# Denominator sums and the product of a head's outputs with their reciprocal, on ScalarE tile by tile instead of on VectorE

## The edit

The reduction and the product are issued by ScalarE, each as four operations, one for each query tile: DEN ahead of the four exponentials of the second period, as a copy with an accumulated sum; FIN between the first and the second exponential of the third period, as a multiplication by a per-row scale. The reciprocal stays on VectorE, two score copies later in its list. ScalarE's loop now has a body of 16 heads instead of two. At the end of the stage ScalarE does the last head's DEN, OC and FIN.

```diff
@@ -533,8 +533,8 @@
         PAIRS = KT // 2
         HEADS = NG * H
         PE_STEPS = "M2 M3 AV0 M4 AV1 N0 N1 FOLD".split()
-        DVE_STEPS = "D0 BIAS FIN DEN D1 INV D2 D3 D4".split()
-        ACT_STEPS = "E0 E1 OC E2 E3".split()
+        DVE_STEPS = "D0 BIAS D1 D2 D3 INV D4".split()
+        ACT_STEPS = "DEN E0 FIN E1 OC E2 E3".split()
 
         assert NM % RING == 1 and all(sum(w) * BANK == NK for w in WIDTH)
 
@@ -552,6 +552,7 @@
         bias = [sb(f"bias{i}", [P, 1], F32, xs) for i in range(2)]
         e_sum = [sb(f"e_sum{i}", [P, TG, NE], F32, xs) for i in range(2)]
         den = sb("den", [P, TG], F32, xs)
+        den_parts = sb("den_parts", [P, TG, NE], F32, xs)
         rden = sb("rden", [P, TG], F32, xs)
         oT = sb("oT", [P, TG, P], F32, xs)
         fold = sb("fold", [P, HD], F32, xs)
@@ -810,23 +811,10 @@
                     nc.vector.tensor_scalar(m_rest[par][:], m_part[par][:], LN255, None, ALU.add, ALU.min,
                                             accum_out=bias[par][:]).then_inc(s_b, 1)
 
-                def denominators(i, b):
-                    dve.wait_ge(s_eu, exped(i * TG + TG - 1, NE - 1))
-                    ge(dve, s_rd, i)
-                    nc.vector.tensor_reduce(den[:], e_sum[b][:], AX.X, ALU.add).then_inc(s_den, 1)
-
                 def invert(i):
                     dve.wait_ge(s_den, i + 1)
                     ge(dve, s_fin, i)
                     nc.vector.reciprocal(rden[:], den[:]).then_inc(s_rd, 1)
-
-                def finish(i, g, h):
-                    if h == 0:
-                        ge(dve, s_as, g * 16)
-                    dve.wait_ge(s_of, i + 1)
-                    dve.wait_ge(s_rd, i + 1)
-                    nc.vector.tensor_tensor(att_g[:, :, h * HD:(h + 1) * HD], pO[:, :, 0:HD],
-                                            rden[:].unsqueeze(2).to_broadcast([P, TG, HD]), ALU.mult).then_inc(s_fin, 1)
 
                 def period(g, h, t):
                     par, hp, i = t % 2, h % 2, g * H + h
@@ -840,13 +828,8 @@
                                 copy_scores(u + 1, int(x[1]), b, t1)
                         elif x == "BIAS":
                             make_bias(u, par)
-                        elif t == 1 and exists(i - 1) and x != "FIN":
-                            if x == "DEN":
-                                denominators(i - 1, 1 - hp)
-                            elif x == "INV":
-                                invert(i - 1)
-                        elif t == 2 and exists(i - 1) and x == "FIN":
-                            finish(i - 1, g, (h - 1) % H)
+                        elif t == 1 and exists(i - 1):
+                            invert(i - 1)
                 for i in range(2):
                     nc.vector.memset(q_op[i][:].bitcast(F32), 0.0).then_inc(s_pad, 1)
                 for g in range(CG):
@@ -865,9 +848,7 @@
                 for h in range(H):
                     for t in range(TG):
                         period(NG - 1, h, t)
-                denominators(HEADS - 1, 1)
                 invert(HEADS - 1)
-                finish(HEADS - 1, NG - 1, H - 1)
 
             @block.scalar
             def _(act):
@@ -883,25 +864,49 @@
                                          bias=bias[par][:], scale=-1.0,
                                          accum_out=e_sum[hp][:, t, j:j + 1]).then_inc(s_eu, 1)
 
+                def denominators(i, b):
+                    act.wait_ge(s_eu, exped(i * TG + TG - 1, NE - 1))
+                    ge(act, s_rd, i)
+                    for t in range(TG):
+                        last = nc.scalar.activation(den_parts[:, t, :], e_sum[b][:, t, :], ACT.Copy,
+                                                    accum_out=den[:, t:t + 1])
+                    last.then_inc(s_den, 1)
+
+                def finish(i, g, h):
+                    if h == 0:
+                        ge(act, s_as, g * 16)
+                    act.wait_ge(s_of, i + 1)
+                    act.wait_ge(s_rd, i + 1)
+                    for t in range(TG):
+                        last = nc.scalar.mul(att_g[:, t, h * HD:(h + 1) * HD], pO[:, t, 0:HD], rden[:, t:t + 1])
+                    last.then_inc(s_fin, 1)
+
                 def copy_products(i):
                     act.wait_ge(s_av, i * TG + TG)
                     ge(act, s_of, i)
                     nc.scalar.copy(oT[:], pO[:]).then_inc(s_oc, 1)
 
-                def period(i, hp, t):
+                def period(g, h, t):
+                    hp, i = h % 2, g * H + h
                     for x in ACT_STEPS:
                         if x[0] == "E":
                             exponential(i * TG + t, i, hp, t, int(x[1]))
-                        elif t == 1 and exists(i - 1):
+                        elif t == 1 and exists(i - 1) and x == "DEN":
+                            denominators(i - 1, 1 - hp)
+                        elif t == 1 and exists(i - 1) and x == "OC":
                             copy_products(i - 1)
-                for hp in range(2):
+                        elif t == 2 and exists(i - 1) and x == "FIN":
+                            finish(i - 1, g, (h - 1) % H)
+                for h in range(H):
                     for t in range(TG):
-                        period(hp, hp, t)
-                with act.Fori(1, HEADS // 2) as pair:
-                    for hp in range(2):
+                        period(0, h, t)
+                with act.Fori(1, NG) as g:
+                    for h in range(H):
                         for t in range(TG):
-                            period(pair * 2 + hp, hp, t)
+                            period(g, h, t)
+                denominators(HEADS - 1, 1)
                 copy_products(HEADS - 1)
+                finish(HEADS - 1, NG - 1, H - 1)
         xs.close()
```

## The computation

```python
def _L0_xattn_ref(x, cond, Wq, bq, Wkv, bkv, Wp, bp):
    ...
    attn = jnp.einsum('bhqd,bhkd->bhqk', q, k)
    attn = jax.nn.softmax(attn.astype(jnp.float32), axis=-1)
    attn = _fq_unsigned(attn, axis=-1)      # to 256 steps of the row's maximum
    out = jnp.einsum('bhqk,bhkd->bhqd', attn, v)
    ...
    return out @ Wp + bp
```

## Where the time went without the edit

| what | number |
|---|---|
| median of 3 runs | 6581.19 us |
| profiled execution: its own time, span | 6572.37 us, 6570.9 us |
| busy: PE, DVE, ACT, POOL | 4523.2, 5686.5, 4572.5, 4505.6 us |
| L803 DVE score copies, x2560 | 4780.3 us busy, 44.4 us idle before them |
| L882 ACT exponentials of 128x2048, x2048 | 1992 ns each; 493.5 us idle before them, for m_rest (the bias) |
| L882 ACT accumulator read-out | 188 ns each |
| L889 ACT COPY of 128x512, x128 | 585 ns each; 232.8 us idle before them, for PE pO |
| L828 DVE product (stretch 1500 to 5000 us) | 225 ns each |
| L816 DVE reduction (same stretch) | 165 ns each |

### Profiler output for the unedited kernel

One profiled execution on the slowest core, in us unless ns is written; L12 is line 12 of the kernel. 1 busy time (PEld: TensorE's weight loads), 2 busy tenths in 40 slices (PEclk: granted clock), 3 DMA queues, 4 the chain that ended last, 5 costly groups with the idle time before them and its releaser, 6 DMA issues. The chain is left out here.

```text
span 6570.9 us, 141175 instructions
## 1 busy us (share of the span) xinstructions
PE 4523.2 (69%) x48970; PEld 2144.1 (33%) x49686; DVE 5686.5 (87%) x7938; ACT 4572.5 (70%) x4949; POOL 4505.6 (69%) x3196
## 2 busy tenths in 40 slices
PE   6736666666666666666666666666666645769999
PEld 3412222222222222222222222222222233454555
DVE  7579999999999999999999999999999955873222
ACT  3328888888888888888888888888888843331111
POOL 1238888888888888888888888888888833420000
PEclk9769999999999999999999999999999977989999
DMA  3137677677677677677777777766766740010000
GB/s 118 51 76 140 139 140 143 138 140 142 139 141 142 135 144 141 139 142 139 141 139 141 141 137 140 144 137 140 142 139 140 138 105 4 0 35 4 6 6 10
DMA packets 2231911, 735.21 MB, mean 112 GB/s; under 512 B 2175779, under 2 KB 2209412, under 8 KB 2225573
## 3 DMA queue, kind: packets, MB, share of 16 engines
q1 hardware_dynamic: 2196261, 576.08, 42.2%
q0 software_dynamic: 35456, 157.33, 13.2%
HBM read 168.97 MB, written 27.26 MB: 30 GB/s over the span
## 5 line engine op out<-in xcount | busy, mean ns | idle before, releaser
L803 DVE TENSOR_SCALAR_CACHE_REDUCE scores<-ring,step 128x2048 f32<-128x2048 f32 (+2 forms) x2560 | 4780.3, 1918 | 44.4 <-PE ring L730 28.0
L882 ACT ACTIVATE n_op<-scores,bias 128x2048 uint8<-128x2048 f32 x2048 | 4075.1, 1992 | 493.5 <-DVE m_rest L810 493.5
L678 POOL CAST nT<-pairs 128x2048 f16<-128x2048 uint8 x2048 | 3791.3, 1890 | 561.0 <-DMA pairs<-n_op 536.7
L730 PE MATMUL ring<-x_all,q_op 128*128 128x512 bf16 x7746 | 2153.7, 386 | 863.2 <-DVE scores L803 773.1
L730 PEld LDWEIGHTS ring<-x_all,q_op 128*128 128x128 bf16 x8192 | 683.0, 98 | 2021.1 <-DVE scores L803 1330.1
L727 PE MATMUL ring<-x_all,q_op 128*128 128x512 bf16 x1793 | 572.9, 390 | 808.0 <-DVE scores L803 780.3
L742 PE MATMUL pO<-nT,v_op 128*32 128x128 f16 x32768 | 660.1, 224 | 20.6 <-POOL nT L678 20.6
L742 PEld LDWEIGHTS pO<-nT,v_op 128*32 128x32 f16 x32768 | 478.5, 98 | 467.1 <-issue 359.2
L727 PEld LDWEIGHTS ring<-x_all,q_op 128*128 128x128 bf16 x2048 | 116.7, 97 | 1035.6 <-DVE scores L803 1028.3
L882 ACT ACTIVATION_READ_ACCUMULATOR n_op<-scores,bias 128x1 f32 x2048 | 384.7, 188 | 0.0
L1637 DVE TENSOR_TENSOR h_up<-h_gate,pUp 128x512 f32<-128x512 f32 x112 | 76.9, 687 | 298.2 <-ACT h_gate L1626 298.2
(11 more groups left out here) (194 smaller groups left out, 3293.2 us busy)
## 6 DMA issues: line engine op xcount, KB each, us to landing
x_all<-keys_transposed POOLq DMA_DIRECT2D x128, 768.0 KB, 8.4
v_st<-value_integers POOLq DMA_DIRECT2D x128, 256.0 KB, 3.5
pairs<-n_op SPq DMA_TRANSPOSE x2048, 2.8
keys_transposed<-kT_s POOLq DMA_DIRECT2D x32, 384.0 KB, 3.5
x_all<-in_x SPq DMA_DIRECT2D x2, 4096.0 KB, 14.9
cT<-in_ctx_T SPq DMA_DIRECT2D x32, 256.0 KB, 3.0
q_op<-queries_transposed POOLq DMA_DIRECT2D x384, 16.0 KB, 8.4
value_integers<-v_int SPq DMA_DIRECT2D x1, 4096.0 KB, 12.2
```

What stands on the lines that cost most here:

```text
L678: nc.gpsimd.tensor_copy(nT[par][:, j * EK:(j + 1) * EK, :].rearrange("p (a c) b -> p a c b", c=2), src).then_inc(s_un, 1)
L730: mm = nc.tensor.matmul(slot(t, j)[:, n * BANK:(n + 1) * BANK], q_op[b][:, t * P:(t + 1) * P], k_op[b][:, at + n * BANK:at + (n + 1) * BAN ...
L803: nc.vector.tensor_scalar(score[t % 2][:, at:at + width * BANK], slot(t, j)[:, 0:width * BANK], step[b][:, t:t + 1], None, ALU.mult, ALU.m ...
L882: nc.scalar.activation(n_op[par][:, j * EW:(j + 1) * EW], score[par][:, j * EW:(j + 1) * EW], ACT.Exp, bias=bias[par][:], scale=-1.0, accu ...
```

## Forecast, written ahead of the run

The prediction took VectorE to set the pace in the attention stage: 6581 us, less 54 us taken off VectorE, plus 9 us for TensorE's later value product, gives 6536 us, range 6510 to 6585.

## On the chip

The kernel now needs 0.53% less time.

The changed kernel takes 6543.19 us, the median of 12 runs (6504.03 to 6569.80); the kernel before, run beside it, 6569.89 us, also of 12 (6560.78 to 6591.67). The ratio is 0.9947 with a 95% interval of 0.9928 to 0.9967, so about 35 us less, 22 to 47 us; the two medians alone stand 27 us apart. The forecast was 45 us less.

The account below looks back on a forecast made before the run.

Parts of the forecast that it names:

- VectorE sets the pace, so its time comes back in full: Attention stage: score copies run almost without a gap; time off VectorE returns in full unless a later ScalarE result starves it.
- The two operations cost VectorE 0.42 us a head, 54 us in all: VectorE, per head: denominators' reduction about 0.1 us of pace, final product 0.32 us; times 128 heads, 54 us.
- ScalarE has room: Per head, four copies (1.0 to 1.2 us) fit a 1.72 us bias wait; multiplications (0.6 to 1.0) repaid at the next.
- TensorE's value product waits for the product and takes 5 to 10 us of the gain: TensorE's value product moves about half a microsecond, ring fills behind have about that slack; 5 to 10 us allowed.
- The other side, slower by 90 us with ScalarE operations of 0.45 us each: Late product delays both later ring fills, stalling about 1.1 us a head, giving 6670 us; slower by over 0.3%: 0.12.

## Looking back

### Why the prediction was right in direction and near in size, and where it was not

**Main cause.** The kernel is faster since VectorE, which set the pace, lost two operations a head. With key loads cut to a sixteenth in both kernels, after which neither had a wait of VectorE for scores of over 1 us, the change took 66 us off (6559.81 to 6493.85 us). With whole key loads about half of that was lost again: some transposes and key loads hold each other up, VectorE's waits for scores grew from 15.4 to 45.5 us, and 35 us were left (ratio 0.9947, 0.9928 to 0.9967).

**The forecast of 6536 us came within 7 us of 6543.19, and that is in part luck.** Three errors offset each other. The gain was put at 54 us and was 63 to 66; the loss was put at 9 us and was 30 to 35; and the sum started from 6581.19 us, the median of 3 runs, where 12 runs gave 6569.89.

**VectorE sets the pace, so its time comes back in full.** Right as long as nothing new starves VectorE: the stage of the score copies shrank from 4876.6 to 4810.2 us with cut key loads, 0.52 us for each of 128 heads. With whole loads only 31.7 us came back, as told below.

**The two operations cost VectorE 0.42 us a head, 54 us in all.** Too small. The prediction counted the product from the end of the bias's read-out (3018.64 us) to the next copy (3018.96 us), 0.32 us. But a copy that follows the bias directly does not wait for that end: in the changed kernel it starts with the read-out, at 3006.08 us. The right measure is from the start of one score copy to the start of the next, with and without the operation: 2.22 against 1.82 us for the product, 2.44 against 2.35 us for the reduction, together 0.49 us and 63 us in 128 heads. The stages gave 66.4 us.

**ScalarE has room.** Right. The four copies with read-outs took 0.76 us (1.0 to 1.2 forecast) in a wait of ScalarE for the bias, the four multiplications 0.62 us (0.6 to 1.0 forecast). ScalarE's idle time ahead of the exponentials fell from 493.5 to 285.5 us, and VectorE's waits for ScalarE in the score copies went from 9.7 to 8.6 us.

The room was there, but the prediction did not ask what the later exponentials and their transposes would meet. That is where the loss of the next step comes from.

**TensorE's value product waits for the product and takes 5 to 10 us of the gain.** This is the step that failed. The wait of AV0, the first value product of the third period, came: 110.4 us in 126 heads or 0.88 us each where half a microsecond was forecast, but it was not the way in which most of the time was lost, and the loss was larger. With cut key loads it was still 109.2 us, and the score copies waited 14.8 us for their ring (TensorE's scores in PSUM), no more than the 15.4 us of the kernel before. The loss needs the whole key load of the next head, which GpSimd issues while transposes of the exponentials are under way; the prediction had no term for it. With whole key loads the changed kernel's stage was 4845.5 us, and with cut ones 4810.2 us: 35 us given back. In the kernel before the same cut changed the stage by 0.6 us (by its runs 19 us of the whole program, ratio 0.9971, 0.9953 to 0.9989; by theirs the changed kernel gained 52 us from the cut). So of 66 us, 35 were lost, which leaves the 31.7 us by which the stage shrank, beside 45 forecast for the program. By the ratios the cut was worth 0.79% to the changed kernel and 0.29% to the kernel before, 33 us more to the changed one, which agrees.

How the loss arises can be followed in the trace. In the changed kernel seven key loads took 13.1 us or more to land, where the usual one takes 8.6 us; the transposes beside them took up to 15.5 us, where the median of all transposes is 2.8. Each was followed, 19 to 20 us later, by a ring wait of 2.6 to 4.3 us, and those seven are all its ring waits over 2 us: GpSimd waits for the transpose, TensorE's value product for the cast, and VectorE for the scores behind it. They make 23.2 us of the 30.1 us by which the ring waits grew. In the one followed, TensorE's granted clock fell to 0.51 after the idle stretch, and four matmuls took 1.64 us instead of 1.04. None of 125 key loads of the kernel before took 13.1 us. The other kernels with whole key loads show the same chain: of 13 more ring waits of over 2 us, each came 18 to 21 us after a key load of 12.6 us or more. Three of them (2.7 to 4.9 us) were in the kernel before with four small ScalarE operations added, where the product was still VectorE's and AV0 never waited for ScalarE; so a slow key load makes the long wait without AV0's wait.

The slow loads are tied to their moment. The table counts heads by the time from the end of the nearest exponential to the issue of the key load (125 heads of each trace). The tenth of a microsecond was picked from these same traces, and one or two heads at its edge can fall on either side by rounding.

| kernel | heads at 0.5 to 0.6 us | of them landing after 11 us | all other heads, landing after 11 us |
|---|---|---|---|
| before | 3 | 1 | 0 of 122 |
| changed | 17 | 11 | 2 of 108 |
| product alone moved | 19 | 9 | 0 of 106 |
| larger ScalarE body only | 9 | 5 | 0 of 116 |
| four more ScalarE operations only | 14 | 7 | 0 of 111 |
| product ahead of the first exponential | 14 | 10 | 0 of 111 |

A transpose is mostly issued 0.26 to 0.36 us behind the end of its exponential (middle value 0.27 us). In the kernel before, 92 of 125 key loads fell between 0.5 us ahead of that end and 0.2 us behind it; the change moved most of them later, and 17 into the bad tenth. With four small ScalarE operations added to the kernel before and nothing removed, 14 fell into it, and the ring waits doubled to 29.7 us; with only the loop body made larger it was 9, and 22.1 us. Neither of the two alone gives the changed kernel's 45.5 us, and their times, 1.0011 (0.9993 to 1.0029) and 1.0018 (1.0001 to 1.0036) of the kernel before, don't say which matters more.

The Trainium skill, page "DMA: Bandwidth & Descriptors", section "Queues, rings and completion order", says of arbitration that each transfer engine takes the queues it has work for in turn, a packet at a time. The trace agrees in that both kinds of transfer were under way together and both came late. It shows besides that a slow load is not one with more to move: in its 13.6 us all queues together moved 1.27 MB, at 93 GB/s, and in the 9.0 us of the next one also 1.27 MB, at 141 GB/s. Nor were there more packets of the transposes' queue (1722 and 1712), but each took about twice as long: 60.3% of 13.6 us of 16 engines against 38.8% of 9.0 us.

**What stays open.** Why a key load at that moment slows both isn't shown; the table is a count, and no kernel was run that moves only the key load by some tenths of a microsecond. Also open is why the changed kernel with the product put ahead of the first exponential ran in 6516.14 us (ratio 0.9920, 0.9894 to 0.9946), 27 us below the changed one by the medians and 18 us by the ratios, whose intervals overlap a little. AV0's wait for the product was gone there, and a wait for the product together with a late cast may cost what it doesn't cost alone. Against that, with the product alone moved AV0 waited 116.8 us for it and the ring waits were 27.6 us, as short as the 27.1 us here. The number of key loads over 11 us was nearly the same, 10 against 13, so the gain may also be partly the luck of few runs and of one trace each: the 12 runs of the changed kernel spread over 66 us, those of the kernel before over 31 us.

**The other side, slower by 90 us with ScalarE operations of 0.45 us each,** did not come about: the multiplications ran at 0.16 us of pace each.

### What to carry to other kernels

Measure what an operation costs a full engine as the difference of two distances from start to start, with and without it; ends overlap, and here a gap read from an end was short by 0.08 us in 0.40. When work moves to an engine with room, look at what the moved finish times meet: here a 768 KB load of keys that fell a few tenths of a microsecond later against the transposes took back half of the gain. A wait on another engine that grows from nothing to 110 us can be almost free, and a handful of waits of 3 us can be most of the loss (23.2 of 30.1 us here), so list the longest ones before the sums. The place of the moved work is worth a try too: with the product ahead of the first exponential the ratio was 0.9920 where it was 0.9947, though the intervals overlap.

### What the runs showed of the hardware

Four ScalarE copies of 128x4 with accumulator read-out ran at a pace of 0.19 us each, read-out overlapped; four multiplications of 128x16 out of PSUM by a scale per row at 0.16 us each (265 ns as single durations). On VectorE, which was full, the product cost 0.40 us of pace for a duration of 225 ns, and the reduction 0.09 us for 165 ns.

A 768 KB load issued by GpSimd 0.5 to 0.6 us behind the end of an exponential, whose transpose had been issued just before, took over 11 us in 43 of 76 heads, and in 2 of 674 at any other moment.

The time ahead of the stage varied between executions by about as much as the change is worth: the first score copy started at 433.5 us in the kernel before, at 438.6 us in the changed one, and between 416.6 and 450.1 us in the experiments, with nearly the same code up to there. In one profiled execution a stage is compared by its own length, not by the end of the program.
